# Attention probabilities transposed by DMA inside SBUF, with the next row's scores ahead of the weighted sum

**Profile.** How to read it: one execution, slowest core, us unless ns; L and a number is a source line. 1 busy time by engine, 2 the same in 40 slices (tenths; PEclk the granted TensorE clock), 3 DMA queues, 4 the chain that set the end, 5 groups by cost and what they waited for, 6 DMA issues and landing times.

```text
span 3319.0 us, 48564 instructions; the slowest of 8 cores (3298.3 to 3319.0 us)
## 1 busy us (share of the span) xinstructions
PE 2908.9 (88%) x17510; PEld 1712.3 (52%) x17510; DVE 2099.8 (63%) x2360; ACT 1062.6 (32%) x1589; POOL 423.4 (13%) x634
## 2 busy tenths in 40 slices
PE   1887558874779999999999899998979999999999
PEld 0333223331445666666676344444546666676765
DVE  3444327764667777777777454454477777777774
ACT  3556225640222333323232221221223333232321
POOL 2000330003200101011111210110001011111110
PEclk9899779997889999999999999999989999999999
DMA  7653795539642222222222743351332222222121
GB/s 178 160 112 89 207 270 146 155 124 267 209 159 83 77 58 71 64 71 64 71 61 53 215 134 103 96 142 46 114 102 77 58 73 62 71 61 73 55 60 39
DMA packets 218763, 359.38 MB, mean 108 GB/s; under 512 B 143840, under 2 KB 144096, under 8 KB 212064
## 3 DMA queue, kind: packets, MB, share of 16 engines
q1 hardware_dynamic: 211152, 328.49, 33.1%
q0 software_dynamic: 5792, 22.02, 4.0%
q10 hardware_dynamic: 1584, 5.77, 0.5%
HBM read 266.05 MB, written 79.69 MB: 104 GB/s over the span
## 4 chain that ended last, share of the span: by engine, by line
PE 66%; DVE 9%; DMA 8%; ACT 8%; issue 5%; SPq 2%; POOL 1%; DVEq 0%; ACTq 0%; POOLq 0%
PE psm L1389 25%; PE psm L1354 25%; PE psm L1522 4%; PE psm L1483 4%; PE mcf L1466 3%; ACT p2b L1137 3%; PE mcf L1457 2%; DMA xring<-x_in 2%; DMA rring<-x_in 2%; DVE p2b L771 2%; ACT xkv L1131 2%; DVE hmx L931 1%; DMA xTa<-xbf 1%; ACT absb L1113 1%; DVE pkv L767 1%
## 5 line engine op out<-in xcount | busy, mean ns | idle before, releaser
L1354 PE MATMUL psm<-xqT,t1b 128*128 128x256 bf16 x8192 | 904.3, 273 | 25.2 <-DMA xqT<-xbf 13.1
L1389 PE MATMUL psm<-t2b,hq 128*128 128x512 fp8e4 x4096 | 900.4, 379 | 1.5 <-DVE oring L885 1.5
L1175 ACT ACTIVATE hb<-psm,ppt,ws 128x256 f32<-128x256 f32 x1024 | 517.0, 561 | 1152.1 <-PE psm L1354 1151.9
L1354 PEld LDWEIGHTS psm<-xqT,t1b 128*128 128x128 fp8e4 x8192 | 803.4, 98 | 127.5 <-issue 26.5
L1389 PEld LDWEIGHTS psm<-t2b,hq 128*128 128x128 bf16 x4096 | 401.2, 98 | 466.3 <-issue 3.9
L931 DVE TENSOR_REDUCE hmx<-hb 128x256 f32<-128x2048 f32 (+2 forms) x160 | 465.5, 2909 | 254.5 <-ACT hb L1175 250.1
L1309 PE MATMUL psm<-xTa,winb 128*128 128x512 bf16 x1536 | 364.0, 400 | 142.1 <-DMA xTa<-xbf 72.0
L619 POOL TENSOR_TENSOR rring<-rring,brow 128x1024 f32<-128x1024 f32 x96 | 229.6, 2393 | 1451.5 <-DMA rring<-xc 722.1
L1309 PEld LDWEIGHTS psm<-xTa,winb 128*128 128x128 bf16 x1536 | 154.2, 102 | 350.9 <-issue 192.6
L912 DVE TENSOR_TENSOR hb<-hb,diag 128x4096 f32<-128x4096 f32 x64 | 283.0, 4422 | 3.7 <-DVE diag L906 0.5
L1322 PE MATMUL psm<-woutb,ybuf 128*128 128x512 bf16 x512 | 146.6, 452 | 131.0 <-DVE oring L858 103.4
(11 more groups left out here) (117 smaller groups left out, 2358.6 us busy)
## 6 DMA issues: line engine op xcount, KB each, us to landing
absb<-w_t SPq DMA_DIRECT2D x32, 1024.0 KB, 6.4
thr_w<-w_t SPq DMA_DIRECT2D x32, 1024.0 KB, 6.1
rring<-x_in SPq DMA_DIRECT2D x32, 512.0 KB, 7.1
xa<-oring SPq DMA_DIRECT2D x32, 512.0 KB, 6.5
xring<-xa SPq DMA_DIRECT2D x32, 512.0 KB, 3.8
rring<-xa SPq DMA_DIRECT2D x32, 512.0 KB, 4.4
xb<-oring SPq DMA_DIRECT2D x32, 512.0 KB, 3.0
xring<-xb SPq DMA_DIRECT2D x32, 512.0 KB, 3.7
```

Of the source, the lines that this page charges most:

```text
L1175: a = scalar.activation(hb[:, hc * 256:(hc + 1) * 256], bank[:, c * 256:(c + 1) * 256], AF.Gelu, bias=b1_pp[:, hc:hc + 1], scale=ws[:, 0:1])
L1354: mm = tensor.matmul(psm[:, o0:o0 + 256], t1b[:, dc * H + hc * 128:dc * H + (hc + 1) * 128], xqT[:, x0:x0 + 256], start=(dc == 0), stop=(d ...
L1389: mm = tensor.matmul(psm[:, o0 + eh * 512:o0 + (eh + 1) * 512], hq[:, (T % 4) * H + hc * 128:(T % 4) * H + (hc + 1) * 128], t2b[:, hc * D ...
```

**Timings so far.**

| | before |
|---|---|
| time, median of 2 runs | 3319.54 us (3317.61 to 3321.47) |
| the profiled execution: its time; span of its slowest core | 3320.5 us; 3319.0 us |
| spans of the 8 cores | 3298.3 to 3319.0 us |
| mean granted TensorE clock, by core | 0.957 to 0.962 |
| busy: PE, DVE, ACT, POOL | 88%, 63%, 32%, 13% |
| chain that ended last: PE, DVE, DMA, ACT | 66%, 9%, 8%, 8% |

**Task.**

```python
x = x + attn_a(layernorm(x))        # projections, short and inner causal convolutions, gates, output projection
x = x + ffn(layernorm(x))           # BitNet linear 1024 -> 4096, gelu, BitNet linear 4096 -> 1024
x = x + attn_b(layernorm(x))        # the stage of the change
x = x + ffn(layernorm(x))

def attn_b(x, W_qkv, b_qkv):        # x: (16, 2048, 1024), one head of 1024
    qkv = jnp.einsum('bsd,ed->bse', x, W_qkv) + b_qkv
    q, k, v = jnp.split(qkv, 3, axis=-1)
    score = jnp.einsum('bqd,bkd->bqk', q, k)
    score = jnp.where(causal, score, -jnp.inf)
    attn = jax.nn.softmax(score / math.sqrt(1024), axis=-1)
    return jnp.einsum('bqk,bkd->bqd', attn, v)
```

**Patch.** The probabilities go from `pb` to `pT` by one DMA transpose a row, issued by SyncE, instead of by transposes on TensorE through `mcb` and copies by VectorE. `pb` has two buffers. Row r + 1's scores are issued ahead of row r's weighted sum, and `proj_v(r + 1)` behind it; VectorE takes the row maximum of r + 1 ahead of the output of row r, and V's eviction behind it. ScalarE's exponential of row r stands ahead of that row's two Q evictions. SyncE stores row r - 1 after the transpose of row r.

```diff
--- before.py
+++ after.py
@@ -65,11 +65,6 @@
 def s_base(r):
 
     return sum((q % NT + 4) // 4 for q in range(r))
-
-
-def p_base(r):
-
-    return sum((q % NT + 8) // 8 for q in range(r))
 
 
 def h_bank(G, b):
@@ -123,12 +118,7 @@
             if b < 8:
                 yield proj_q(b, 2 * (r % 4))
                 yield proj_q(b, 2 * (r % 4) + 1)
-            if 28 <= r < TT - 1:
-                yield ("V", 2 * r + 2)
-                yield ("V", 2 * r + 3)
-            for g in range((r % NT + 8) // 8):
-                yield ("P", p_base(r) + g)
-            if r < 28:
+            if r < TT - 1:
                 yield ("V", 2 * r + 2)
                 yield ("V", 2 * r + 3)
 
@@ -253,7 +243,8 @@
     vb = at(56 * K, "vb", [128, 16 * D], BF16)
     xThi = at(88 * K, "xThi", [128, 4 * DC * 512], BF16)
     qT = at(120 * K, "qT", [128, 2 * DC * 512], BF16)
-    pb = at(136 * K, "pb", [128, S], BF16)
+    pb0 = at(150 * K, "pb0", [128, S], BF16)
+    pb1 = at(136 * K, "pb1", [128, S], BF16)
     vb16 = at(140 * K, "vb16", [128, D], BF16)
     pT = at(142 * K, "pT", [128, 2 * S], BF16)
 
@@ -346,8 +337,7 @@
     s_neg = sem("s_neg")
     s_exp = sem("s_exp")
     s_rinv = sem("s_rinv")
-    s_pt = sem("s_pt")
-    s_pe = sem("s_pe")
+    s_pt = [sem("s_pt0"), sem("s_pt1")]
     s_av = sem("s_av")
 
     s_dve = sem("s_dve")
@@ -358,7 +348,7 @@
         kind, n = MISC[m]
         return {"I": (s_y, n + 1), "W": (s_ws, n + 1), "G": (s_ge, n + 1), "U": (s_ue, 1), "K": (s_ke, n + 1),
                 "C": (s_ce, 1), "M": (s_mr, n + 1), "R": (s_rbe, n + 1), "Q": (s_qe, n + 1),
-                "V": (s_ve, n + 1), "P": (s_pe, n + 1)}[kind]
+                "V": (s_ve, n + 1)}[kind]
 
     def mf(key):
         b = MISC_AT[key] % 2
@@ -567,10 +557,18 @@
             for r in range(TT):
                 if r + 8 < TT:
                     transpose_x(64 + r + 8)
+                sync.wait_ge(s_exp, r + 1)
+                if r >= 2:
+                    sync.wait_ge(s_av, r - 1)
+                nk = (r % NT + 1) * 128
+                sync.dma_start(out=pT[:, r % 2 * S:r % 2 * S + nk].rearrange("p (c n) -> p c n", n=128),
+                               in_=(pb0, pb1)[r % 2][:, 0:nk], transpose=True).then_inc(s_pt[r % 2], 16)
+                if r:
+                    store(64 + r - 1)
                 if r + 9 < TT:
                     load_x(64 + r + 9 + 3)
-                if r in (26, 27):
-                    load_x(96 + r - 26 + 3)
+                if r in (27, 28):
+                    load_x(96 + r - 27 + 3)
                 if r in (29, 30):
                     transpose_x(96 + r - 29)
                 if r == 30:
@@ -581,7 +579,7 @@
                     sync.wait_ge(s_av, 32)
                     for n in range(4):
                         load_t2(1, n)
-                store(64 + r)
+            store(95)
 
         attn_a(0)
         attn_a(1)
@@ -1046,9 +1044,9 @@
         def attn_b():
             out_ffn(0, 31)
             v_evict(0)
+            row_max(0)
             for r in range(TT):
                 qi, par = r % NT, r % 2
-                row_max(r)
                 if r + 9 < TT:
                     stats(64 + r + 9)
                 if 0 < r and r + 7 < TT:
@@ -1057,19 +1055,10 @@
                     stats(96 + r - 26)
                 if r in (28, 29):
                     quant_x(96 + r - 28)
-                if 28 <= r < TT - 1:
-                    v_evict(r + 1)
-                if r == TT - 1:
+                if r < TT - 1:
+                    row_max(r + 1)
+                else:
                     h_max(1, 0)
-                for g in range((qi + 8) // 8):
-                    n = min(1024, (qi + 1) * 128 - g * 1024)
-                    vector.wait_ge(s_pt, p_base(r) + g + 1)
-                    if r >= 2:
-                        vector.wait_ge(s_av, r - 1)
-                    vector.tensor_copy(pT[:, par * S + g * 1024:par * S + g * 1024 + n],
-                                       mb(("P", p_base(r) + g))[:, 0:n]).then_inc(s_pe, 1)
-                if r < 28:
-                    v_evict(r + 1)
                 vector.wait_ge(s_exp, r + 1)
                 fence()
                 vector.reciprocal(mcol[:, 8 * par + 7:8 * par + 8], csum[:, par:par + 1]).then_inc(s_rinv, 1)
@@ -1078,6 +1067,8 @@
                 vector.wait_ge(s_rinv, r + 1)
                 vector.scalar_tensor_tensor(o, psm[:, av0(r):av0(r) + 1024], mcol[:, 8 * par + 7:8 * par + 8], res,
                                             OP.mult, OP.add).then_inc(s_res, 1)
+                if r < TT - 1:
+                    v_evict(r + 1)
 
         csum = cc[:, 2:4]
         ffn(0)
@@ -1217,16 +1208,14 @@
             for r in range(TT):
                 par, nk = r % 2, (r % NT + 1) * 128
                 nq = 8 * (r // 4 + 1) + 2 * (r % 4)
+                scalar.wait_ge(s_neg, r + 1)
+                if r >= 2:
+                    scalar.wait_ge(s_pt[par], 16 * (r // 2))
+                    scalar.wait_ge(s_rinv, r - 1)
+                scalar.activation((pb0, pb1)[par][:, 0:nk], psm[:, 0:nk], AF.Exp, bias=mcol[:, 8 * par + 6:8 * par + 7],
+                                  scale=1.0 / 32.0, accum_out=cc[:, 2 + par:3 + par]).then_inc(s_exp, 1)
                 if r < 28:
                     q_evict(nq)
-                scalar.wait_ge(s_neg, r + 1)
-                if r:
-                    scalar.wait_ge(s_pt, p_base(r))
-                if r >= 2:
-                    scalar.wait_ge(s_rinv, r - 1)
-                scalar.activation(pb[:, 0:nk], psm[:, 0:nk], AF.Exp, bias=mcol[:, 8 * par + 6:8 * par + 7],
-                                  scale=1.0 / 32.0, accum_out=cc[:, 2 + par:3 + par]).then_inc(s_exp, 1)
-                if r < 28:
                     q_evict(nq + 1)
                 if r + 9 < TT:
                     norm(64 + r + 9)
@@ -1492,37 +1481,29 @@
             for c in range(8):
                 proj_q(c)
             proj_v(0)
+            scores(0)
             for r in range(TT):
                 s, qi, par = r // NT, r % NT, r % 2
-                scores(r)
                 if r < 28:
                     nq = 8 * (r // 4 + 1) + 2 * (r % 4)
                     proj_q(nq)
                     proj_q(nq + 1)
-                if 28 <= r < TT - 1:
+                if r < TT - 1:
+                    scores(r + 1)
+                else:
+                    mm1(1, 0)
+                if r:
+                    tensor.wait_ge(s_res, 64 + r)
+                tensor.wait_ge(s_ve, 2 * r + 2)
+                tensor.wait_ge(s_pt[par], 16 * (r // 2 + 1))
+                for kt in range(qi + 1):
+                    for eh in range(2):
+                        mm = tensor.matmul(psm[:, av0(r) + eh * 512:av0(r) + (eh + 1) * 512],
+                                           pT[:, par * S + kt * 128:par * S + (kt + 1) * 128], v_at(16 * s + kt, eh),
+                                           start=(kt == 0), stop=(kt == qi))
+                mm.then_inc(s_av, 1)
+                if r < TT - 1:
                     proj_v(r + 1)
-                if r == TT - 1:
-                    mm1(1, 0)
-                for g in range((qi + 8) // 8):
-                    m = misc(("P", p_base(r) + g))
-                    tensor.wait_ge(s_exp, r + 1)
-                    for c in range(min(8, qi + 1 - 8 * g)):
-                        lo = (8 * g + c) * 128
-                        mm = tensor.transpose(mcb[:, m * 1024 + c * 128:m * 1024 + (c + 1) * 128], pb[:, lo:lo + 128],
-                                              identb[:])
-                    mm.then_inc(s_pt, 1)
-                if r < 28:
-                    proj_v(r + 1)
-                tensor.wait_ge(s_res, 64 + r)
-                tensor.wait_ge(s_ve, 2 * r + 2)
-                for g in range((qi + 8) // 8):
-                    tensor.wait_ge(s_pe, p_base(r) + g + 1)
-                    for kt in range(8 * g, min(8 * g + 8, qi + 1)):
-                        for eh in range(2):
-                            mm = tensor.matmul(psm[:, av0(r) + eh * 512:av0(r) + (eh + 1) * 512],
-                                               pT[:, par * S + kt * 128:par * S + (kt + 1) * 128], v_at(16 * s + kt, eh),
-                                               start=(kt == 0), stop=(kt == qi))
-                mm.then_inc(s_av, 1)
 
         tensor.wait_ge(s_const, 64)
         tensor.wait_ge(s_init, 2)
```

**Estimate beforehand.** TensorE was taken to set the pace in the attention stage. Removed work and waits less three new waits, 64 - 28 - 17 - 6 = 13 us off, gave 3307 us, range 3278 to 3350.

**Effect.** Run time went down by 1.4%.

The changed kernel takes 3274.36 us against 3318.03 us for the kernel before (medians of all runs): 44 us less. The ratio is 0.9863 with a 95% interval of 0.9848 to 0.9877, so 45 us or 1.4% faster.

A forecast was written before the change was run, and what follows sets the result against it.

The forecast's parts named there:

- what is removed: Attention stage, TensorE: 272 transposes, 22.6 us, and waits for the exponential, evictions and copies go; together 64 us off.
- two new waits: Attention stage, TensorE: about 17 us for the second feed-forward's weights and 6 us for Q evictions are added.
- The wait for the next stage's weights: Before the second feed-forward's first product: four 1024 KB loads, exposed behind V's last projection, add about 17 us.
- The scores' wait for the Q evictions: In every fourth row the scores wait for the Q eviction just issued: 7 times about 0.9 us, 6 us.
- the 28 us of waits for `pT` in short rows: First six or seven rows of a sequence: exponential about 5.5 us late, weighted sum waits 1 to 4 us a row.
- late landings: Strongest slower case: DMA transposes land after, say, 15 us, every row's weighted sum waits 2 to 3 us; about 3355 us.

**Why the time fell by 45 us, and why the prediction missed it.**

**The main cause.** TensorE paces the attention stage, and the change takes two things off it: 272 transposes of 22.6 us, and 41.5 us of idle time around them (for the exponential, for VectorE's copies, for ScalarE's and VectorE's evictions from the shared banks). The DMA transposes that replace them cost next to nothing only because the projections of V and Q and the next row's scores now stand on TensorE between a row's exponential and its weighted sum. Both halves are needed:

| probabilities transposed by | old order | new order |
|---|---|---|
| TensorE | 3319.6 us | 3303.3 us |
| DMA | 3311.6 us | 3274 us |

With the DMA transposes alone, in the old order, TensorE waited 48.7 us for them, and the gain, 8 us by the medians, cannot be told from none (ratio 0.9985, 0.9968 to 1.0002). By an estimate from two rows, about 7 us of that wait came from SyncE issuing two transposes late, behind a load that was itself held up; the rest is the transposes' landing with too little work in front of the weighted sum. With the order alone it was 16 us. Together it is 45 us, and the wait for `pT` is 1.1 to 2.9 us.

**Right: what is removed.** The prediction counted 64 us of transposes and waits off TensorE (22.6 and 41). All of it went. It did not count that the products run faster once the gaps are gone: the weighted sum's mean fell from 389 to 379 ns, 4.7 us for the 544, and V's projection by 1.5 us. In the kernel before, the granted clock was 0.89 of full speed over 2336 to 2352 us, a stretch with waits of 2.3 and 0.5 us in it, and 1.00 over the 11 us behind it. The Trainium skill, page "TensorE: Matmul & The Clock Gate", Part 4 (PE-mode transpose), says that a transpose on TensorE lands in PSUM and needs a VectorE copy after it. The trace of the kernel before agrees: 48 such copies, for which TensorE waited 6.1 us ahead of the weighted sum and 7.9 us ahead of V's projection.

**Right in kind, a little off in size: two new waits.** The wait for the next stage's weights, now loaded only after V's last projection, was put at 17 us and is 13.1 on core 0 (15.1 on core 7); with that one projection moved ahead again the wait is gone and the kernel is 15 us faster still. The scores' wait for the Q evictions was put at 6 us and is 7.6 us, in exactly 7 rows.

**Wrong: the 28 us of waits for `pT` in short rows.** This is the step that failed, and it makes up 25 us or more of the 33 us by which the forecast was too high; the rest is the shorter wait for the weights (3.9 us) and the faster products (6.2 us), less 3 us by which two small new costs were larger than reckoned. It said that the exponential stands on ScalarE behind a norm whose statistics VectorE takes after the row maximum, and so starts 5.5 us late. The transpose would then land 5.3 us or more after it, and in the six or seven shortest rows of a sequence, with 9 to 13 us of work on TensorE to cover that, the weighted sum would wait 1 to 4 us a row. The trace of the changed kernel has 1.1 to 2.9 us of such waits in all. In the diff the statistics stand ahead of the next row's maximum: `row_max(r + 1)` was put behind `stats`, where the copies to `pT` and V's eviction had been. The timeline of row 2 in the changed kernel, core 4, shows it:

```profile
1892.13 0.68 DVE L703 BATCH_NORM_STATS2 st<-xring 128x6 f32<-128x512 f32 x1
...
1896.54 1.24 ACT L1099 ACTIVATE xbf<-xring,nm,rstd 128x1024 bf16<-128x1024 f32 x1 [0.88 <-POOL nm L612]
...
1897.39 0.21 DVE L1031 TENSOR_SCALAR mcol<-mcol,c_pp 128x1 f32<-128x1 f32 x1
...
1897.81 0.58 ACT L1215 ACTIVATE pb<-psm,mcol 128x384 bf16<-128x384 f32 x1
...
1899.66 1.24 SPq L564 DMA_TRANSPOSE pT<-pb  x1
...
1905.62 1.24 PE L1501 MATMUL psm<-vb,pT 128*128 128x512 bf16 x5
```

The statistics start at 1892.1, while TensorE is still on Q's projection; the norm ends at 1897.8 and the exponential starts then, 0.2 us after the maximum is ready. The transpose is issued at 1899.7, and the weighted sum that needs it starts at 1905.6 with no wait. With the median landing of 3.5 us that leaves some 2 us to spare even in this short row.

With the maximum really put ahead of the statistics the kernel took 3311.8 us, close to what was forecast, yet for another reason: the exponential was 5.5 us late, but `pT` was waited for only 4.6 us, while Q's projection waited 26.4 us for VectorE's late evictions of V. So the step failed twice, on the order in the diff and on which wait that order would lengthen. Its landing time was too long as well, 5.3 us against a median of 3.5. What a late exponential alone would have cost stays open, because the waits of Q's projection gave those transposes more time.

**Did not come about: late landings.** The prediction's strongest case for a slower kernel had the transposes of up to 2048 columns land after 15 us, so that every row's weighted sum waits 2 to 3 us and the kernel takes about 3355 us. That time lay outside its own range, which ended at 3350. The median landing is 3.5 us. The longest on core 4, 12.3 us, is the last row's, issued behind the weights' load and hidden behind the product of the second feed-forward; with the load started earlier the longest is 5.9 us.

**What to carry to other kernels.**

Moving a transpose from TensorE to DMA pays where independent TensorE work stands between the producer and the consumer; change the order and the engine together, and measure neither alone as the value of the other. Read for each engine where the diff puts a new instruction among its neighbours, as the row maximum ahead of or behind the statistics was worth 37 us here. When the last use of a buffer moves later in a loop, look at the last iteration: what is loaded into that room may be wanted at once.

**What the runs showed of the hardware.**

TensorE pays for gaps twice. In the changed kernel it stood still for 13 us before the second feed-forward; over 2326 to 2339 us on core 4 its mean granted clock was 0.64, over the 13 us behind it 0.83, between the 1.2 and 2.4 GHz levels, and then 1.00:

```profile
2326.00:2339.00 13.00, 0.08 (x1) 0.11 (x2) 2.09 (x4) 0.00 (x0) 1.20 (x4) 0.64 0.94 345
2339.00:2352.00 13.00, 13.00 (x101) 10.80 (x101) 2.44 (x1) 7.21 (x12) 0.00 (x0) 0.83 0.31 100
2352.00:2369.00 17.00, 17.00 (x158) 15.24 (x157) 14.05 (x14) 11.31 (x22) 3.52 (x5) 1.00 0.00 1
```

(The columns are the stretch and its length, busy time of PE, PEld, DVE, ACT and POOL, granted clock, DMA share, GB/s.) The Trainium skill, page "TensorE: Matmul & The Clock Gate", Part 1 (The HAM clock gate), says that a clock gate follows how busy TensorE has been of late; the rows agree. In the old order with DMA transposes, with waits for `pT` of up to 11.5 us ahead of them, the weighted sum's products were 7% slower than in the changed kernel (406 against 379 ns).

A DMA transpose was issued slowly right behind large loads. Issuing `pT` takes SyncE's queue 1.1 us at the least and 1.3 us in the median, but right behind the four 1024 KB loads 10.3 us:

```profile
2326.01 1.97 SPq L434 DMA_DIRECT2D t1b<-t_s  x4
2328.13 10.25 SPq L564 DMA_TRANSPOSE pT<-pb  x1
```

The store behind it on SyncE was issued only at 2338.5, when the transpose had been. With the loads issued some 8 us ahead of the transpose, the issue took 2.9 us.

Page "Advanced Engine Details and Errata" of the Trainium skill, section "X-Bar Transpose (TRN2)", has transposing DMAs as fast as regular ones. No run here moves the same bytes both ways. In the attention stage of the changed kernel an x transpose of 128 x 1024 bf16 (256 KB) landed in 4.5 us in the median, and plain loads of 512 KB in 3.8 us (into `xring`) and 4.7 us (into `rring`). Half the bytes took about the same time, which speaks against the statement for transfers of this size but does not settle it.
